# Expert rows added onto the activations by indirect DMA, and a graph tile's division placed in the next tile's last chunk

### What is the reference?

```python
# graph attention, both layers (106250 edges, 8 heads)
denom = jax.ops.segment_sum(e_exp, dst, num_segments=n_nodes)
probs = e_exp / denom[dst]
out = jax.ops.segment_sum(xh[src] * probs[:, None, :], dst, num_segments=n_nodes)
...
# experts: x is (1, 6250, 256), W1 (8, 256, 1024), W2 (8, 1024, 256)
top_p, top_idx = jax.lax.top_k(jax.nn.softmax(xt @ Wr + br), 2)
weights = top_p / top_p.sum(axis=-1, keepdims=True)
h = jax.nn.gelu(jnp.einsum('end,edh->enh', xe, W1) + b1[:, None, :], approximate=False)
y = jnp.einsum('enh,ehd->end', h, W2) + b2[:, None, :]
sel = jnp.take_along_axis(jnp.transpose(y, (1, 0, 2)), top_idx[:, :, None], axis=1)
x = x + (weights[:, :, None] * sel).sum(axis=1)
```

### What does the change do?

Two things are changed. First, each row sent to `xs` carries two more numbers, its target node and its weight, in place of an identity number. The expert loop multiplies the result rows by the weight on VectorE, and the indirect DMA adds them onto `x3` in device memory; each such DMA is issued once the one before has landed. Rows that only fill a tile go to 128 spare rows behind `x3`. The combining stage is replaced by seven copies from `x3` to the output, in device memory both, on the queues of SP and ACT. Second, `finish` of a graph tile runs in the next tile's last chunk and not in its first.

```diff
-XW = D + 1
+XW = D + 2
...
                     if first_layer and not ends:
                         products(t + 1 if closes else t, i + 1)
-                    if opens and not start:
-                        dve.wait_ge(cs_ok, i + 1)
+                    if closes and not (isinstance(t, int) and t == 0):
+                        dve.wait_ge(cs_ok, i)
                         dve.sem_inc(pace, 1)
...
-                    pool.iota(zero[:, D:XW].bitcast(I32), pattern=[[0, 1]], base=2 * N, channel_multiplier=1).then_inc(zeroed, 1)
+                    pool.iota(zero[:, D:D + 1], pattern=[[0, 1]], base=N, channel_multiplier=1, allow_small_or_imprecise_dtypes=True).then_inc(zeroed, 1)
...
                     sp.dma_start(dr["xs"].rearrange("(t p) c -> p t c", p=Q), over(zero[:], 1, MT)).then_inc(z_out, 16)
-                    sp.wait_ge(z_out, 16)
+                    sp.dma_start(dr["x3"][N:N + Q, :], zero[:, 0:D]).then_inc(z_out, 16)
+                    sp.wait_ge(z_out, 32)
...
-                    ch.link(v.tensor_scalar(wgt[0][:], best[1][:], 1.0, None, ALU.add))
-                    ch.link(v.reciprocal(wgt[0][:], wgt[0][:]))
-                    v.tensor_tensor(wgt[1][:], best[1][:], wgt[0][:], ALU.mult)
+                    ch.link(v.tensor_scalar(wgt0[:], best[1][:], 1.0, None, ALU.add))
+                    ch.link(v.reciprocal(wgt0[:], wgt0[:]))
+                    v.tensor_copy(goals[:, 0, :, 1], wgt0[:])
+                    v.tensor_tensor(goals[:, 1, :, 1], best[1][:], wgt0[:], ALU.mult)
...
-                            v.tensor_copy(xrow[:, r, :, D:XW].bitcast(I32), ids[:, :, bass.ds(t, 1)]).then_inc(idx_ok, 1)
+                            v.tensor_copy(xrow[:, r, :, D:XW], goals[:, :, bass.ds(t, 1), :].rearrange("p k a c -> p k (a c)")).then_inc(idx_ok, 1)
...
-                        pool.iota(ids[:, k, :], pattern=[[1, NT]], base=k * N, channel_multiplier=NT).then_inc(iotas, 1)
+                        pool.iota(goals[:, k, :, 0], pattern=[[1, NT]], base=0, channel_multiplier=NT, allow_small_or_imprecise_dtypes=True).then_inc(iotas, 1)
...
-                    pool.dma_start(goal[:], dr["xs"][:, D:XW].rearrange("(t q) o -> q (t o)", q=Q), allow_slow_non_contiguous=True).then_inc(goal_in, 16)
-                    with pool.Fori(0, n + 1) as u:
+                    pool.dma_start(goal[:], dr["xs"][:, D:XW].rearrange("(t q) o -> q t o", q=Q), allow_slow_non_contiguous=True).then_inc(goal_in, 16)
+
+                    def add(u, first):
                         for b in range(2):
-                            pool.wait_ge(ys_ok, 2 * u + (b + 1))
+                            t = 2 * u + b
+                            pool.wait_ge(ys_ok, t + 1)
                             pool.sem_inc(pace, 1)
-                            pool.indirect_dma_start(out=dr["ys"], out_offset=bass.IndirectOffsetOnAxis(ap=goal_b[b][:, 0:1], axis=0),
-                                                    in_=ys[:, b, :], in_offset=None).then_inc(y_out[b], 16)
-                    for b in range(2):
-                        pool.wait_ge(y_out[b], 16 * (n + 1))
-                        pool.sem_inc(pace, 1)
+                            if not (first and b == 0):
+                                pool.wait_ge(y_out, 16 * t)
+                                pool.sem_inc(pace, 1)
+                            pool.indirect_dma_start(out=dr["x3"], out_offset=bass.IndirectOffsetOnAxis(ap=goal_b[b][:, 0:1], axis=0),
+                                                    in_=ys[:, b, :], in_offset=None, compute_op=ALU.add).then_inc(y_out, 16)
+                    peeled(pool, n + 1, add)
+                    pool.wait_ge(y_out, 32 * (n + 1))
+                    pool.sem_inc(pace, 1)
...
-                                dve.wait_ge(y_out[b], 16 * u)
-                            v.tensor_copy(goal_b[b][:], goal[:, bass.ds(t, 1)].bitcast(I32))
-                            v.tensor_tensor(ys[:, b, :], pY[b][:], flat(b2[:, bass.ds(e, 1), :]), ALU.add).then_inc(ys_ok, 1)
+                                dve.wait_ge(y_out, 16 * (t - 1))
+                            v.tensor_tensor(ys[:, b, :], pY[b][:], flat(b2[:, bass.ds(e, 1), :]), ALU.add).then_inc(sch, 1)
+                            v.tensor_copy(goal_b[b][:], goal[:, bass.ds(t, 1), 0])
+                            dve.wait_ge(sch, t + 1)
+                            dve.sem_inc(pace, 1)
...
-            T = lambda n: m2.sem("e2_" + n)
-            R, B = 5, 3
-            x3 = m2.sb("e2_x3", [P, NT, D])
-            yr = m2.sb("e2_yr", [P, B, 2, R, D])
-            y_in = [T(f"y_in{b}") for b in range(B)]; vch = T("vch"); done = T("done"); o_out = T("o_out")
+            o_out = m2.sem("e2_o_out")
+            B, W = 6, 6144
+            part = lambda ap, g: ap[g * (W // B):(g + 1) * (W // B), :].rearrange("(p t) c -> p (t c)", p=128)
             with nc.Block() as block:
                 @block.sync
                 def _(sp):
-                    xv = dr["x3"].rearrange("(p t) c -> p t c", t=NT)
-                    yv = [dr["ys"][k * N:(k + 1) * N, :].rearrange("(p t) c -> p t c", t=NT) for k in range(2)]
-                    for g in range(NT // R):
-                        if g >= B:
-                            sp.wait_ge(done, g - B + 1)
-                        ts = slice(g * R, (g + 1) * R)
-                        sp.dma_start(x3[:, ts, :], xv[:, ts, :]).then_inc(y_in[g % B], 16)
-                        for k in range(2):
-                            sp.dma_start(yr[:, g % B, k, :, :], yv[k][:, ts, :]).then_inc(y_in[g % B], 16)
+                    for g in range(0, B, 2):
+                        sp.dma_start(part(out, g), part(dr["x3"], g)).then_inc(o_out, 16)
+                    sp.dma_start(out[W:N, :], dr["x3"][W:N, :]).then_inc(o_out, 16)
+                    sp.wait_ge(o_out, 16 * (B + 1))
 
                 @block.scalar
                 def _(act):
-                    ov = out.rearrange("(p t) c -> p t c", t=NT)
-                    for g in range(NT // R):
-                        act.wait_ge(done, g + 1)
-                        act.dma_start(ov[:, g * R:(g + 1) * R, :], x3[:, g * R:(g + 1) * R, :]).then_inc(o_out, 16)
-                    act.wait_ge(o_out, 16 * (NT // R))
-
-                @block.vector
-                def _(dve):
-                    v = nc.vector
-                    ch = Chain(dve, vch)
-                    for g in range(NT // R):
-                        dve.wait_ge(y_in[g % B], 48 * (g // B + 1))
-                        for k in range(2):
-                            for r in range(R):
-                                t = g * R + r
-                                last = v.scalar_tensor_tensor(x3[:, t, :], yr[:, g % B, k, r, :], wgt[k][:, t:t + 1], x3[:, t, :], ALU.mult, ALU.add)
-                            if k == 0:
-                                ch.link(last)
-                            else:
-                                last.then_inc(done, 1)
+                    for g in range(1, B, 2):
+                        act.dma_start(part(out, g), part(dr["x3"], g)).then_inc(o_out, 16)
+                    act.wait_ge(o_out, 16 * (B + 1))
...
-              "agg0": scratch("agg0", (NPAD, D)), "agg1": scratch("agg1", (NPAD, D)), "x2": scratch("x2", (N, D)), "x3": scratch("x3", (N, D)),
+              "agg0": scratch("agg0", (NPAD, D)), "agg1": scratch("agg1", (NPAD, D)), "x2": scratch("x2", (N, D)), "x3": scratch("x3", (N + Q, D)),
```

More of the change, by code:

```diff
@@ L1585, in experts @@
         flat = lambda ap: ap.rearrange("p a c -> p (a c)")
-        pos = [m.sb(f"e_pos{k}", [P, NT], I32) for k in range(2)]
-        wgt = [m.sb(f"e_wgt{k}", [P, NT]) for k in range(2)]
         owner = m.sb("e_owner", [1, MT + 1], I32)
@@ L1625, in experts @@
             posf = m2.sb("e0_posf", [P, NT])
+            pos = [m2.sb(f"e0_pos{k}", [P, NT], I32) for k in range(2)]
+            wgt0 = m2.sb("e0_wgt0", [P, NT])
             idx = [[m2.sb(f"e0_idx{r}{k}", [P, 1], I32) for k in range(2)] for r in range(R)]
             xrow = space[:].rearrange("p (r k c) -> p r k c", r=R, k=2)
-            ids = m2.sb("e0_ids", [P, 2, NT], I32)
+            goals = m2.sb("e0_goals", [P, 2, NT, 2])
             pT = [m2.ps(f"e0_pT{b}", [128, 2, 128]) for b in range(2)]
@@ L1654, in _ @@
                     sp.wait_ge(x3_ok, 1)
-                    sp.dma_start(dr["x3"].rearrange("(p t) c -> p t c", t=NT), x3[:]).then_inc(x_out, 16)
+                    sp.dma_start(dr["x3"][0:N, :].rearrange("(p t) c -> p t c", t=NT), x3[:]).then_inc(x_out, 16)
                     sp.wait_ge(x_out, 16)
@@ L1854, in experts @@
             xs = m2.sb("e1_xs", [Q, 2, D])
-            goal = m2.sb("e1_goal", [Q, MT])
+            goal = m2.sb("e1_goal", [Q, MT, 2])
             goal_b = [m2.sb(f"e1_goal{b}", [Q, 1], I32) for b in range(2)]
@@ L1865, in experts @@
             w_in = T("w_in"); x_in = [T("x_in0"), T("x_in1")]; xT_ps = T("xT_ps"); xT_ok = T("xT_ok"); h_ok = T("h_ok"); g_ok = T("g_ok")
```

(13 more changed lines are left out.)

### What did one profiled run look like?

One profiled execution on the slowest core, in us unless ns is written; L12 is line 12 of the kernel. 1 busy time (PEld: TensorE's weight loads), 2 busy tenths in 40 slices (PEclk: granted clock), 3 DMA queues, 4 the chain that ended last, 5 costly groups with the idle time before them and its releaser, 6 DMA issues. The chain is left out here.

```text
span 5419.4 us, 81262 instructions
## 1 busy us (share of the span) xinstructions
PE 3255.3 (60%) x11762; PEld 2192.8 (40%) x11763; DVE 2463.6 (45%) x5143; ACT 1645.6 (30%) x6294; POOL 2375.4 (44%) x2491
## 2 busy tenths in 40 slices
PE   1320778788888804986266666666404069999930
PEld 0210444444444403665244444444304047777720
DVE  3522677777777715853143444444205123333322
ACT  0221344444444501412133344434205312222200
POOL 2364666666666630010576677777611701111100
PEclk9965999999999956986587788888755589999975
DMA  4333333343334435002244344444332341111112
GB/s 144 113 63 68 97 95 95 94 99 97 96 98 102 97 104 155 0 1 78 52 107 102 104 110 113 113 113 110 97 130 104 84 124 33 33 33 33 33 76 124
DMA packets 337346, 477.21 MB, mean 88 GB/s; under 512 B 199884, under 2 KB 249547, under 8 KB 336419
## 3 DMA queue, kind: packets, MB, share of 16 engines
q0 software_dynamic: 130112, 329.75, 23.4%
q1 hardware_dynamic: 197932, 133.11, 8.4%
q10 hardware_dynamic: 9256, 13.87, 0.9%
HBM read 385.01 MB, written 91.29 MB: 88 GB/s over the span
## 5 line engine op out<-in xcount | busy, mean ns | idle before, releaser
L811 POOL DMA_INDIRECT g_rows<-rows,g_recs x1856 | 1754.6, 945 | 805.3 <-issue 552.8
L850 PE MATMUL g_pA<-g_msg,k_ident 128*128 128x264 f32 x3712 | 1135.5, 458 | 729.2 <-DVE g_msg L968 686.6
L850 PEld LDWEIGHTS g_pA<-g_msg,k_ident 128*128 128x128 f32 x3712 | 799.7, 225 | 1082.3 <-issue 934.3
L926 ACT ACTIVATE g_accs<-g_pA,g_cs x2928 | 675.1, 304 | 454.2 <-PE g_pA L852 437.8
L968 DVE TENSOR_TENSOR g_msg<-g_rows,g_pp 128x1024 f32 x464 | 564.1, 1216 | 205.8 <-ACT g_pp L907 163.9
L838 PE MATMUL g_pE<-g_ew,g_recT 128*128 128x512 f32 x936 | 465.9, 621 | 30.3 <-ACT g_recT L884 21.8
L1902 POOL DMA_INDIRECT ys<-e_ys,e_goal x102 | 98.9, 970 | 763.8 <-DVE e_ys L2044 763.8
L906 ACT ACTIVATE g_msg<-g_dd (+1 forms) x464 | 113.6, 245 | 860.1 <-DVE g_dd L1004 727.4
L992 DVE TENSOR_REDUCE g_al<-g_prod (+1 forms) x232 | 298.4, 1286 | 158.0 <-ACT g_prod L895 90.3
L1953 PE MATMUL e_pY<-e_w,e_hT 128*128 x1632 | 369.0, 379 | 1.7 <-DVE e_hT L2035 1.7
L1934 PE MATMUL e_pH<-e_w,e_xT 128*128 x816 | 369.2, 595 | 0.1
(11 more groups left out here) (359 smaller groups left out, 3989.0 us busy)
## 6 DMA issues: line engine op xcount, KB each, us to landing
g_rows<-rows,g_recs POOLq DMA_INDIRECT x1856
e_w<-in_L_ffn_W SPq DMA_DIRECT2D x16, 1024.0 KB
xs<-f_zero SPq DMA_DIRECT2D x1, 13621.0 KB
e_xs<-xs SPq DMA_DIRECT2D x102, 128.0 KB
e_x<-x SPq DMA_DIRECT2D x20, 625.0 KB
e_yr<-ys SPq DMA_DIRECT2D x20, 625.0 KB
g_recs<-slots SPq DMA_DIRECT2D x468, 8.0 KB
rows<-p_row SPq DMA_DIRECT2D x50, 132.8 KB
```

Of the source, the lines that this page charges most:

```text
L811: pool.indirect_dma_start(out=rows[:, r, j, :], out_offset=None, in_=rows_d, in_offset=bass.IndirectOffsetOnAxis(ap=recs[:, r, 4 * j:4 * j ...
L850: t_.matmul(pA[:, b, 0:MW], K["ident"][:], msg[:, b, j, :], start=(j == 0), stop=False)
L926: last = s.activation(to[:, h, :], of[:, h, :], ACT.Copy, scale=row_of(cs[:, b2, h:h + 1]))
```

### How long did it take before?

| what | before |
|---|---|
| time, median of 3 | 5426.09 us |
| the profiled execution: its own time, its span | 5421.13 us, 5419.4 us |
| PE, DVE, ACT, POOL busy in the span | 3255.3, 2463.6, 1645.6, 2375.4 us |
| gathers of the graph stages (POOL L811) | 1856, 945 ns of one |
| writes of expert rows to `ys`, from issue to landing | 2.4 us |
| first and last write of expert rows issued at | 4398.8 us, 5203.1 us |
| first read of the combining stage issued at | 5214.78 us |

### Faster or slower?

The edit saved 4.1% of the run time.

The kernel after takes 5200.39 us, the median of 8 runs (5192.72 to 5204.84), against 5423.91 us for the kernel before in the same session. The ratio is 0.9586, with a 95% interval of 0.9575 to 0.9596: 4.1% faster. The profiled execution took 5196.6 us, its span is 5194.9 us.

What follows compares the result with a forecast made beforehand. The prediction took the data-moving end as the largest term, TensorE as the expert loop's limit and VectorE's wait as likely on the first graph stage's path. It summed 5426 - 155 - 70 + 4 = 5205 us, range 5135 to 5275 us.

Steps and rivals of the forecast that it cites:

- the end bound by moving data: Combining stage at the kernel's end: 205 us set by moving 25.6 MB at 125 GB/s, VectorE working only 41.37 us.
- the adds hidden: Expert loop: GpSimd idles 7.5 us between writes, so serial adding DMAs stay hidden if each lands within about 7 us.
- the wait for the copied sum: Graph stages: VectorE stood still 227.4 us in 96 tiles; moving the division removes this, likely on the first stage's path.
- The length of the new copies: Kernel's end: seven copies move 6.4 MB in 50 us, allowed 35 to 90 us, removing about 155 us.
- the expert loop pays next to nothing: Expert loop: TensorE is busy 802.82 of 806 us, extra VectorE and GpSimd work stays off the path; under 5 us lost.
- The strongest way to the other side: Expert loop: adds land after more than 10 us, tiles take about 11 us, kernel about 5520 us; chance of slower 0.06.
- The limit for a landing: Expert loop: an adding DMA must land within about 7 us to stay hidden; the plain write takes 2.4 us.
- the division's move: Graph stages: running the division later removes VectorE's wait, giving 65 us in the first and 5 to 10 us in the second.
- halve VectorE's 227.4 us of waiting: Graph stages: the first stage's share of VectorE's wait was taken as half of 227 us, with 65 us expected back.
- gathers set the pace: Second graph stage: GpSimd's gathers of 945 ns, some 300 ns apart, set its pace, so only 5 to 10 us gained.
- nearly all: Range of the total, 5135 to 5275 us: said to cover no gain from the division as well as nearly all of it.

### Why was the prediction right, and where only its sum was?

The forecast was 5205 us in a range of 5135 to 5275 us, and the measured 5200.39 us lie 5 us from it. The direction was right, and so were the main mechanisms: the end bound by moving data, the adds hidden, the wait for the copied sum on the path of the first graph stage. That the sum came so close is luck: the end gave 28 us more than forecast, the graph stages 27 us less.

**Main cause of the outcome.** 182.6 of the 224.5 us came from the end of the kernel. The stage that read three tensors, weighted, added and stored (25.6 MB in 205 us) became copies of 6.4 MB in 23 us. Two things lie in that: a quarter of the bytes, and the shape of the transfers. The old stage's transfers had 125 parts on their outer dimension and ran at a DMA share of 0.30, the new ones have 128 and run at 0.84. With the new copies cut in 125 parts the kernel after took 5231.2 us and not 5200.4, and its copies 52.8 us: the bytes alone give 152.5 of the 182.6 us, and the shape adds 30. With the copies cut in 128 parts of the same kind it stayed at 5202.5 us. With the old stage alone cut over 128 partitions (its weights left out) the kernel before went from 5421.8 to 5295.6 us: the shape alone gives 126 us, and the bytes add 57.

**That the end is bound by moving data** was right: VectorE worked 41 of 205 us, and the same work over 128 partitions took 80 us in all.

**The length of the new copies** was the first term that was mis-sized. The forecast took the old stage's 125 GB/s for them and got 50 us, from an allowed 35 to 90; they took 23 us, outside that range, and the end gained 183 us and not 155. The sum itself was sound for the old shape (52.8 us in 125 parts). The step that failed took the rate of one shape for that of device memory and carried it to transfers of another shape, though the same row showed the DMA engines busy only 0.30 of the time. The share was not lost in gaps between transfers: in the middle of the old stage (5225 to 5400 us) it was 0.32 at 132 GB/s, with 130 to 134 GB/s in every slice between, and in the middle of the same stage over 128 partitions (5225 to 5280 us) 1.01 at 411 GB/s, that is all of the 16 engines. It agrees with the Trainium skill (DMA: Bandwidth & Descriptors, the section on why a DMA increments its semaphore by 16): a transfer is spread over the largest number of engines, up to 16, that divides its slowest dimension. By that rule, as an estimate, 125 parts use 5 of 16 engines, a share of 0.31, and 128 use all 16. No run here names the engines that worked. But beside its data each transfer has 5 packets under 512 B in 125 parts (200 for 40 transfers) and 16 in 128 parts (144 for 9), which fits.

**That the expert loop pays next to nothing** (under 5 us) was right. The first to the last tile took 804.3 us before and 804.6 us after, TensorE busy 802 of 805 us. VectorE's multiplication took 0.35 us a tile, and the serial add fits: with each add issued twice, one add and the start of the next took 4.6 us, of a tile's 7.97 us. The strongest way to the other side, adds that land so late that tiles wait for them, was a real mechanism that was not reached: with two adds in a row the tile took 9.27 us and the kernel 5338.0 us. The limit for a landing, forecast at about 7 us, was well placed: a tile's 7.97 us less the 0.8 us from a landing to the next start are 7.2 us. The landing was measured at 3.8 us.

**That the division's move gives 65 us in the first graph stage and 5 to 10 us in the second** was wrong in both numbers: they gained 13 and 29 us. The total of 43 us (5243.9 us with the division put back, 5200.4 us without) is less than 70. The first error was to halve VectorE's 227.4 us of waiting between the two stages: in the first (560 to 1880 us) it was 57.6 us, in the second (2720 to 3820 us) 162.8 us, 1.2 and 3.5 us a tile.

```profile
DVE g_den L972 <- ACT g_accf L919: 57.6, 48, 1.3
...
DVE g_den L972 <- ACT g_accf L919: 162.8, 46, 4.5
```

In the first stage even those 57.6 us gave only 13, because the division moved to where VectorE turns to the next tile. That turn takes 2.5 us from the start of the last operation to the next tile's first, in all three placements (2.45, 2.47 and 2.47 us). Before, the 1.2 us products operation ran under it and VectorE idled 1.2 us; with the division last, only 0.4 us ran under it and it idled 2.05 us. With the division put in front of the products the same kernel took 5146.66 us, that idle time fell from 95.9 to 57.3 us, and the stage took 1293.1 us, 65.5 less than before. So the wait was on the path, as the forecast said, and a gain of about 65 us was there to be had. The forecast left out what stands next to the new place, and 0.8 to 0.9 us of each turn was handed back.

In the second stage the forecast said that gathers set the pace and nearly nothing could be gained. The stage gained 29 us. Per gather it took 1.291 us before (3870.9 - 2674.3 over 927) and 1.260 us after. These are GpSimd's waits within the second stage before,

```profile
POOL g_rows L811 <- issue: 249.9, 786, 3.5
POOL g_rows L811 <- DVE g_msg L968: 46.7, 65, 2.9
```

and after:

```profile
POOL g_rows L811 <- issue: 240.4, 789, 0.3
POOL g_rows L811 <- DVE g_msg L968: 25.9, 85, 0.3
```

The last number is the longest wait: before, GpSimd stood still up to 2.9 us for VectorE's messages and up to 3.5 us in gaps that the profile puts to "issue"; after, never more than 0.3 us. With the division put back the long waits returned (2.6 and 2.4 us) and the stage took 1215.5 us, so they come with the division's old place. That VectorE, held by `accf`, freed GpSimd's buffers late is the likely way from one to the other; it was not tested by itself. VectorE now waits for rows (317.9 us in 2720 to 3820 us, before 62.5), so this stage has little more to give on VectorE. The step that failed read a mean gap of 300 ns as the gathers' own pace. It was a mean over short gaps and a few long ones, and the long ones, with the same engine's waits for messages, could go.

One thing more was mis-stated: the range is said to cover "nearly all" of the division's wait, but from its upper end without any gain, 5275 us, to its lower end, 5135 us, it covers 140 of the 227 us. It also has no room for copies of 90 us together with no gain from the division, which would be 5315 us.

### What carries over to other kernels?

Read the DMA share beside the GB/s before a rate is carried over to other transfers. A steady share of 0.3 was here a matter of the transfers' shape and not of memory, and 128 parts in place of 125 were worth 126 us before a byte was saved. In this kernel other stages still load in 125 parts. VectorE waits 167.9 and 153.1 us for such loads after the change, of which 84.3 and 87.5 us are a single wait each that begins before the load is issued; that the rest would shrink was not tried. When work is moved off a wait, look at what it will stand next to: in front of a loop's turn put the longest operation last, since it runs under the turn's 2.5 us.

### What did the runs show of the hardware that I had not expected?

- The outer count of a transfer set its rate in these runs: 125 parts gave 121 GB/s (device memory to device memory) and 125 GB/s (through on-chip memory) at a share of 0.30, 128 parts 275 to 279 GB/s at 0.84 and 320 GB/s at 0.80. With 128 parts, pieces of 6 KB apart were as fast as merged ones; 5 KB pieces were run in 125 parts alone, and no other count was tried.
- In the last stages of these runs each transfer left small packets beside its data, under 512 B: 5 in 125 parts, 16 in 128 parts. The number can be read from a profile and went with the rate.
- An indirect DMA that adds 128 rows of 1 KB onto device memory costs 1.56 us of GpSimd and lands 3.8 us after its issue, against 0.97 and 2.4 us for one that writes. Adds in series follow each other every 4.6 us.
- VectorE's turn from one tile's loop to the next took 2.45 to 2.47 us from the start of the last operation, and shows in the profile only as "issue" idle of what that operation doesn't cover: 1.2 us after one of 1.2 us, 2.05 us after one of 0.4 us.
